# Row buffers and transfer order at the start of a fused attention and recurrence kernel: sixteen buffers for the first batch, nine for the second

**Trace summary.** How to read it: one execution, slowest core, us unless ns; L and a number is a source line. 1 busy time by engine, 2 the same in 40 slices (tenths; PEclk the granted TensorE clock), 3 DMA queues, 4 the chain that set the end, 5 groups by cost and what they waited for, 6 DMA issues and landing times.

```text
span 3330.5 us, 90138 instructions; the slowest of 8 cores (3316.8 to 3330.5 us)
## 1 busy us (share of the span) xinstructions
PE 3231.2 (97%) x29360; PEld 2481.4 (75%) x29360; DVE 2036.8 (61%) x5710; ACT 1448.7 (43%) x3233; POOL 426.8 (13%) x394
## 2 busy tenths in 40 slices
PE   4899999999999999999999999999899999999996
PEld 3677777777777777777777777777588888888842
DVE  4566666666666666666666666654455555555457
ACT  3445445445445445445445544544433232322243
POOL 3111111111111111111111111100000000000012
PEclk9999999999999999999999999999999999999998
DMA  8966777776777776677666565552522223222349
GB/s 208 212 170 155 179 172 158 182 168 163 179 167 160 181 163 165 178 168 167 156 164 174 149 167 152 147 166 79 178 80 68 83 80 76 74 77 74 102 158 297
DMA packets 406235, 499.37 MB, mean 150 GB/s; under 512 B 298848, under 2 KB 331616, under 8 KB 395296
## 3 DMA queue, kind: packets, MB, share of 16 engines
q1 hardware_dynamic: 397248, 459.91, 51.8%
q0 software_dynamic: 8416, 33.56, 6.3%
q10 hardware_dynamic: 128, 0.13, 0.0%
HBM read 390.64 MB, written 77.73 MB: 141 GB/s over the span
## 4 chain that ended last, share of the span: by engine, by line
PE 92%; DMA 5%; DVE 1%; SPq 1%; issue 1%; ACT 0%; POOL 0%; DVEq 0%; ACTq 0%; POOLq 0%
PE PB L1257 23%; PE PA L1158 23%; PE PB L1112 7%; PE PA L1097 7%; PE PA L1310 7%; PE PA L1326 7%; PE PB L1310 3%; PE PB L1326 3%; PE PA L1177 3%; PE PB L1280 3%; DMA y<-x1r 2%; DMA xs<-xg 1%; PE PB L1237 1%; PE PB L1189 1%; PE PB L1212 1%; PE PB L1200 1%
## 5 line engine op out<-in xcount | busy, mean ns | idle before, releaser
L1001 ACT ACTIVATE ex<-PA 128x512 bf16<-128x512 f32 (+13 forms) x1792 | 750.7, 423 | 1139.5 <-PE PA L1097 1137.5
L1257 PE MATMUL PB<-wb,lnf 128*128 128x256 bf16 x7168 | 932.1, 273 | 10.0 <-DVE va L798 9.3
L1158 PE MATMUL PA<-lnf,wb 128*128 128x512 bf16 (+1 forms) x4096 | 923.1, 353 | 0.1
L1257 PEld LDWEIGHTS PB<-wb,lnf 128*128 128x128 bf16 x7168 | 643.9, 98 | 78.9 <-issue 11.6
L1158 PEld LDWEIGHTS PA<-lnf,wb 128*128 128x128 bf16 x4096 | 395.2, 98 | 238.5 <-issue 1.5
L1097 PE MATMUL PA<-qb,kf 128*128 128x512 bf16 (+13 forms) x1792 | 513.4, 293 | 4.8 <-ACT ex L1001 4.6
L551 POOL TENSOR_SCALAR lnb<-xs,nm,rs 128x1024 bf16<-128x1024 f32 x219 | 261.2, 1193 | 1607.3 <-ACT rs L911 1607.3
L798 DVE CAST va<-PB 128x256 bf16<-128x256 f32 x896 | 376.4, 420 | 77.7 <-PE PB L1257 75.1
L1112 PEld LDWEIGHTS PB<-ex,va 128*65 128x65 bf16 x3584 | 306.3, 112 | 121.3 <-issue 1.4
L1112 PE MATMUL PB<-ex,va 128*65 128x256 bf16 (+13 forms) x3584 | 386.0, 230 | 0.6 <-ACT avs L922 0.5
L817 DVE CAST kf<-PA 128x512 bf16<-128x512 f32 (+1 forms) x512 | 316.4, 618 | 102.9 <-PE PA L1158 90.9
(11 more groups left out here) (188 smaller groups left out, 4070.8 us busy)
## 6 DMA issues: line engine op xcount, KB each, us to landing
xs<-xg SPq DMA_DIRECT2D x251, 512.0 KB, 4.8
wb<-wscr SPq DMA_DIRECT2D x60, 2048.0 KB, 8.5
xs<-xm SPq DMA_DIRECT2D x32, 512.0 KB, 3.8
x1d<-xs SPq DMA_DIRECT2D x32, 512.0 KB, 2.7
x1r<-x1d SPq DMA_DIRECT2D x32, 512.0 KB, 6.8
y<-x1r SPq DMA_DIRECT2D x32, 512.0 KB, 7.2
wscr<-wb SPq DMA_DIRECT2D x4, 2048.0 KB, 15.1
rbt<-rd SPq DMA_DIRECT2D x64, 128.0 KB, 4.0
```

What stands on the lines that cost most here:

```text
L1001: sc.activation(sub3(ex[A % NEX], 512 * pl + vs, [256, 2], [1, 256 - vs]), sub3(SP2[pl], vs, [256, 2], [1, 256 - vs]), AF.Exp, scale=1.0 / ...
L1158: mm = te.matmul(k_bank(u, k)[:, 0:w], wb[u % 2][:, 256 * dmc + 128 * hl:256 * dmc + 128 * (hl + 1)], lnf[b % 2][:, 2048 * dmc + 512 * g4: ...
L1257: mm = te.matmul(VP[G % 2], lnf[b % 2][:, 2048 * dmc + 128 * i:2048 * dmc + 128 * (i + 1)], wb[u % 2][:, 2048 + 256 * dmc:2048 + 256 * (dm ...
```

**Starting point.**

- median time of 3 runs: 3333.89 us
- lowest of them: 3330.62 us
- profiled execution, its own time: 3332.13 us
- its span, slowest core: 3330.5 us
- spans of the 8 cores: 3316.8 to 3330.5 us
- TensorE busy: 3231.2 us, 97%
- VectorE busy: 2036.8 us, 61%
- ScalarE busy: 1448.7 us, 43%
- GpSimd busy: 426.8 us, 13%
- HBM read, written: 390.64 MB, 77.73 MB

**Reference program.**

```python
x = x + layernorm(attention(layernorm(x), w_q, w_k, w_v, w_u, b_u))
x = x + layernorm(ffn(layernorm(x), wf, uf, bf, wi, ui, bi, wc, uc, bc, wo, uo, bo, in_c))

def attention(x):                      # causal, 16 heads of 64
    q, k, v = x @ w_q, x @ w_k, x @ w_v    # q and k scaled by 1/sqrt(64)
    att = softmax(where(causal, q @ k.T, -inf))
    return (att @ v) @ w_u + b_u

def ffn(x):                            # a scan over the 16 batches
    def step(c, xt):
        ft = sigmoid(xt @ wf.T + c @ uf.T + bf)
        it = sigmoid(xt @ wi.T + c @ ui.T + bi)
        gt = tanh(xt @ wc.T + c @ uc.T + bc)
        return ft * c + it * gt, None
    c_final, _ = lax.scan(step, in_c, x)
    return tanh(x @ wo.T + c_final @ uo.T + bo)
```

**Patch.**

- Row buffers. Before, tiles 4 to 8 had five buffers of their own (`xw`) and all others shared four (`xs`). After, the 16 tiles of the first batch have a buffer each: four `xs`, five `xw`, seven `xl` laid over the second half of `lnf`, which is written from the second batch's first transpose on. The second batch goes round nine of them, `xs` and `xw`; from tile 32 on there are four again. Each buffer has one semaphore.
- The second batch's tiles 16 to 19 leave group 0. `ln_steps` puts tiles 16 to 31 at G = 15 + 11(z - 16)//5, or 15 to 48, where tiles 20 to 31 had been at 14 to 47.
- Order. Loads 0 to 3 go first; loads 4 to 7 wait until the keys' weights of quad 0 have landed, loads 8 to 15 until the values' weights have. GpSimd casts these two once tile 2 has landed, and the weights of queries and turned keys once tile 7 has and tiles 0 to 5 are applied. Quad 1's casts move from GpSimd's step 4 to its steps 8 and 9, and loads 16 to 18 and 19 to 24 follow behind the landing of its values' and its turned keys' weights.

```diff
--- before.py
+++ after.py
@@ -45,8 +45,18 @@
 
 def ln_steps():
 
-    return {max(4 * TS * (z // 16 - 1) + 7 * (z % 16) // 2 - 4, TS + 3 * (z - 20)): z
-            for z in range(20, NZ)}
+    return {max(4 * TS * (z // 16 - 1) + 7 * (z % 16) // 2 - 4, TS + 1 + 11 * (z - 16) // 5): z
+            for z in range(16, NZ)}
+
+
+def x_slot(z):
+
+    return z if z < 16 else (z - 16) % 9 if z < 32 else z % 4
+
+
+def x_prior(z):
+
+    return [y for y in range(z) if x_slot(y) == x_slot(z)]
 
 
 def sub4(a, off, d1, d2, d3):
@@ -154,8 +164,10 @@
     exl = at("exl", 192, BF16)
     xw = [at(f"xw{i}", 1024, F32, o_wu + 4096 * i) for i in range(XW)]
 
+    xl = [at(f"xl{i}", 1024, F32, o_lnf1 + 4096 * i) for i in range(7)]
+
     def xt(z):
-        return xw[z - 4] if 4 <= z < 4 + XW else xs[z % 4]
+        return (xs + xw + xl)[x_slot(z)]
 
     def ln_out(z):
         return lnr[z // 16 % 2][z % 16 - 14] if z % 16 >= 14 else lnb[z % 4]
@@ -241,8 +253,7 @@
         s_lfe = sem("s_lfe")
         s_ladd = sem("s_ladd")
         s_cf = {n: sem("s_cf_" + n) for n in FFN}
-        s_x = [sem(f"s_ldx{i}") for i in range(4)]
-        s_xw = [sem(f"s_xw{i}") for i in range(XW)]
+        s_x = [sem(f"s_ldx{i}") for i in range(16)]
         s_tp = sem("s_tp")
         s_tev = sem("s_tev")
         s_tr = [sem(f"s_tr{i}") for i in range(4)]
@@ -306,21 +317,18 @@
         SETUP = 5
 
         def x_landed(eng, z):
-            if 4 <= z < 4 + XW:
-                eng.wait_ge(s_xw[z - 4], 16)
-            else:
-                eng.wait_ge(s_x[z % 4], 16 * (1 if z < 4 else (z - 4 - XW) // 4 + 2))
+            eng.wait_ge(s_x[x_slot(z)], 16 * (len(x_prior(z)) + 1))
 
         blk = E(nc.Block())
 
         @blk.sync
         def _(sp):
             def load_x(z):
-                if z >= 4 + XW:
-                    sp.wait_ge(s_ap, z - 3 if z >= 8 + XW else z - 7)
+                if z >= 16:
+                    sp.wait_ge(s_ap, x_prior(z)[-1] + 1)
                 b, j = divmod(z, 16)
                 sp.dma_start(out=xt(z), in_=xg[b, 128 * j:128 * (j + 1), :]
-                             ).then_inc(s_xw[z - 4] if 4 <= z < 4 + XW else s_x[z % 4], 16)
+                             ).then_inc(s_x[x_slot(z)], 16)
 
             def transpose_ln(z):
                 b, j = divmod(z, 16)
@@ -419,7 +427,13 @@
                              ).then_inc(s_x1r[f % 8], 16)
 
 
-            for z in range(4 + XW):
+            for z in range(4):
+                load_x(z)
+            sp.wait_ge(s_wck[0], 16)
+            for z in range(4, 8):
+                load_x(z)
+            sp.wait_ge(s_wcv[0], 16)
+            for z in range(8, 16):
                 load_x(z)
             sp.dma_start(out=mtab, in_=masks_d).then_inc(s_small, 16)
             sp.dma_start(out=bgate, in_=bgate_d).then_inc(s_small, 16)
@@ -437,15 +451,20 @@
                         sp.wait_ge(s[(u - 1) % 2], 16 * ((u - 1) // 2 + 1))
                     sp.dma_start(out=wscr[u - 1], in_=wb[(u - 1) % 2]
                                  ).then_inc(s_wst[(u - 1) % 2], 16)
-                if G < 16 - XW:
-                    load_x(4 + XW + G)
-                if 10 <= G < 14:
-                    transpose_ln(6 + G)
-                    load_x(10 + G)
+                if G == 9:
+                    sp.wait_ge(s_wcv[1], 16)
+                    for z in range(16, 19):
+                        load_x(z)
+                if G == 11:
+                    sp.wait_ge(s_wct[1], 16)
+                    for z in range(19, 25):
+                        load_x(z)
                 if G - 5 in at_step:
                     z = at_step[G - 5]
                     transpose_ln(z)
-                    if z + 4 < NZ:
+                    if z + 9 < 32:
+                        load_x(z + 9)
+                    elif z >= 28 and z + 4 < NZ:
                         load_x(z + 4)
                 if i == 6 and 1 <= a <= 64:
                     broadcast_row(a - 1)
@@ -525,7 +544,6 @@
                     gp.dma_start(out=wb[u % 2][:, 2048 * k:2048 * (k + 1)], in_=src[u]
                                  ).then_inc(done[u % 2], 16)
 
-            cast_w(0)
             gp.wait_ge(s_setup, 1)
             gp.affine_select(out=identb, in_=identb, compare_op=ALU.not_equal,
                              fill=1.0, base=0, pattern=[[-1, 128]], channel_multiplier=1
@@ -565,15 +583,21 @@
                 gp.tensor_scalar(l2b[w % 2], x1t[w % 2], lrs[w % 2][:, 0:1],
                                  lnmr[w % 2][:, 0:1], ALU.mult, ALU.add).then_inc(s_l2a, 1)
 
+            gp.wait_ge(s_x[2], 16)
+            cast_w(0, (0, 1))
             for z in range(PRE):
                 apply_ln(z)
+            gp.wait_ge(s_x[7], 16)
+            cast_w(0, (2, 3))
             at_step = ln_steps()
             for G in range(END + TS):
                 A, i = G - TS, G % TS
-                if G < TS:
+                if PRE + G < 16:
                     apply_ln(PRE + G)
-                if G == 4:
-                    cast_w(1)
+                if G == 8:
+                    cast_w(1, (0, 1))
+                if G == 9:
+                    cast_w(1, (2, 3))
                 if G - 3 in at_step:
                     apply_ln(at_step[G - 3])
                 if G in (TS + 1, 2 * TS + 1):
@@ -635,7 +659,7 @@
 
             def ln_first(z):
                 x_landed(ve, z)
-                if 4 <= z < 16:
+                if 4 <= z < 36:
                     ve.wait_ge(s_ap, z - 3)
                 chain(ve.bn_stats(bnb[z % 4][:, 0:6], xt(z)[:, 0:512]))
 
```

**After the run.** The edit hardly moved the run time (-0.38%).

| | before | after |
|---|---|---|
| median time of 7 executions | 3333.89 us | 3322.04 us |
| lowest | 3330.62 us | 3314.36 us |
| profiled execution, own time | 3332.13 us | 3323.49 us |
| span, slowest core | 3330.5 us | 3321.9 us |
| spans of the cores | 3316.8 to 3330.5 us | 3305.2 to 3321.9 us |

The ratio is 0.9962, with a 95% interval of 0.9951 to 0.9972: 9 to 16 us of 3333.89 us, 12.7 us in the middle. It is clear of noise and far inside 2%. The ratios leave out executions in which one die ran at a lower clock, while the ranges and medians hold them; where too few others are left, no ratio is given.

What follows compares the result with a forecast made beforehand. From about 85 us on TensorE is nearly always busy, so only the start, where it waits for row tiles, can move. 3333 us less 18 saved plus 3 given back makes 3318 us, between 3301 and 3334.

Steps and rivals of the forecast that it cites:

- The hole in the transfers: First group: 70 GB/s from 40 us on, as buffers were not free; sixteen buffers remove it, 18 us less.
- The last tile of the batch: First batch's loading: 12.6 MB at 233 GB/s, 54 us, plus 3 us for hand-overs; landing near 57 us, not 75.
- Casts put behind the row tiles: First group: the second quad's casts, behind the last row tiles, no longer share engines with them; part of the 18 us.
- Some 3 us are given back: Behind the first group: second quad's first step may wait for casts, four second-batch tiles move there; 3 us lost.
- The stall in the third quad: Third quad: query product comes 47.1 us after the one before, the next 35.9 us; costs 11 us in both kernels.
- the first term: First group: the 18 us saved because the last row tile lands near 57 us, not 75.
- The strongest way to the other side: VectorE waits for second-batch tiles held behind casts; TensorE stops twice, some 14 us each; 3343 us, no chance of its own.

**Why the forecast was right, and which step of it missed.**

The forecast was 3318 us (3301 to 3334), from 18 us saved in the first group, 3 us given back behind it, and a stall in the third quad taken as the same 11 us in both kernels. The time went from 3333.89 to 3322.04 us, ratio 0.9962 (0.9951 to 0.9972), or 12.7 us. The range held it, and the direction was right. One term of the sum was wrong.

In what follows, the query product of a quad is the one group of 16 matrix products that TensorE runs once a quad (L1177 in the kernel before); its start serves as a milestone, given as the median of the eight cores.

**The main cause of the gain is the sixteen row buffers, together with the second batch's tiles leaving group 0.** With four recycled buffers, transfers fell to 70 GB/s from 40 to 50 us, and the load that followed shared the engines with quad 1's casts and took 24.70 us. With a buffer for each tile 342 GB/s moved in that stretch, TensorE's wait of 14.3 us for tile 14 or 15 fell to 0.2 us, and quad 0's query product came at 57.8 us in the median core, not at 78.4. The sixteen buffers alone, put into the kernel before, brought that product to 61.0 us, but the time only to a ratio of 0.9985 (0.9975 to 0.9996), since VectorE then had to wait in group 0 for tiles 16 to 19: 26.1 us from quad 0's product to quad 1's, against 16.4 us with those tiles moved out (there the second batch has nine buffers too) and 18.8 us with them moved out, four buffers for the second batch and the new order. The third part, the order of loads and casts, is worth nothing that can be measured: with it undone the ratio was 0.9968 (0.9953 to 0.9982).

**Point by point.**

- *The hole in the transfers costs the first group some 18 us.* Right. The product of quad 0 came 20.6 us earlier. The last tile of the batch was forecast to land at 57 us; VectorE took its first statistics at 52.06 us without a wait. It landed sooner since the engines moved 267 to 342 GB/s from 30 to 50 us, and not the 233 GB/s of the busy stretch that the forecast took. With that, waiting for tiles is no longer what sets the group's pace: TensorE was at work for 9.31, 8.95 and 9.75 of each 10 us from 30 to 60 us, and VectorE for 9.01 of those from 40 to 50. That fits with 5 us in landing giving under 3 us more in the milestone, though no run tells it apart.
- *Casts put behind the row tiles no longer share the engines with them, which is part of the gain.* This was not needed. With quad 1's casts back at GpSimd's step 4 and no load held, 298 to 335 GB/s moved from 30 to 50 us and quad 0's product came at 59.2 us. With all loads queued early, the casts beside them cost 1.4 us at that product, and the time is the same.
- *Some 3 us are given back while quad 1 starts.* Right in size: 1.9 us from quad 0 to quad 1 and 1.1 us from quad 1 to quad 2, by the medians.
- *The stall in the third quad stays as it is.* This is the step that failed. It was read off as 47.1 minus 35.9 us, 11 us in both kernels, and carried over, with no look at what sets its length. From quad 2 to quad 3 the median core took 46.6 us before and 52.8 us after; against 36.0 us for a quad without a stall, the term grew from 10.6 to 16.8 us. Of these 6.2 us the first term, 2.6 us too small, hid a part. That the sum was off by no more than 2.3 us is thus in part luck: two errors of opposite sign.
- *The strongest way to the other side, VectorE held in program order for row tiles of the second batch.* VectorE was held in program order, but by another transfer. In the slowest core it waited 9.0 us in all for row tiles and 19.0 us for the broadcast of the softmax row sums. The 3343 us named for this case leave out the 3 us given back: 3318 and two stops of 14 us make 3346.

**Why the stall grew.** Normalizing a finished quad needs a row of reciprocal sums, which ScalarE had sent to HBM at 117.8 us. The broadcast of that row, 128 KB, stands in SyncE's stream behind transposes, row loads and a 2 MB store of bf16 weights. SyncE reached it at 133.25 us and it landed 21.56 us later. VectorE waited 19.0 us for it (9.6 to 25.1 us by core, 4.8 to 10.8 us in the kernel before), and with it the evictions that TensorE needs. With the row broadcast from ScalarE's queue and nothing else changed, the quad took 39.4 us, not 52.8; the same edit in the kernel before took it from 46.6 to 38.3 us. So it is one stall in both kernels, and its cause is the place of a small urgent transfer in a full queue. Split by the traces, the row's way from ScalarE's sending it off to its landing took 27.5 us before (mean of the cores; 20.9 us until SyncE issued it, 6.7 us to land) and 34.2 us after (18.6 and 15.6 us). The quad takes that way plus 17.3 to 19.4 us in every core of both kernels. So the growth is in the landing: 5.8 to 7.2 us by core before, 12.1 to 21.6 us after.

A part of this is the 2 MB store. The change moved the transpose and the row load that had stood between store and broadcast, so the store went out 17.1 to 27.0 us ahead of the broadcast before, and 0.4 to 2.5 us ahead after. With the store alone moved behind the broadcast the quad took 45.0 us; on the same chip, with the store ahead of it and the casts of the first group in their old order, it took 52.2 us. But the landing took 11.6 us even so (7.0 to 19.1 us), not 6.7, so the store is not all of it; what else makes the landing longer is open. The time until the issue belongs to the transposes and row loads that hold SyncE: with four buffers for the second batch, and so fewer loads ahead, it fell from 18.6 to 11.9 us while the landing stayed at 16.5 us. The quad then took 47.5 us, but VectorE waited longer for row tiles, and there was no gain in time (0.9973, 0.9961 to 0.9985). With the row on ScalarE's queue the two parts were 8.2 and 12.8 us, and 3.4 us of the stall were left.

The Trainium skill, in "DMA: Bandwidth & Descriptors", section "Issuing engines are not separate DMA queues", says that DMAs issued by ScalarE, SyncE or GpSimd run on the same 16 engines and interleave, and that issuing from several engines saves only the sequencer's time, "which is usually small relative to the DMA itself". The trace agrees with the first half: from ScalarE's queue the 128 KB row took 13.17 us to land in the slowest core in those busy microseconds, twice the 6.5 us of the kernel before. It doesn't agree with the second here: the issue came 18.6 us after the row had been sent off on SyncE and 8.2 us on ScalarE (means of the cores), and these 10.4 us are not small beside the 12.8 us that the transfer then took.

**What to carry to other kernels.**

When a kernel waits for input at its start, look for the stretch in which transfers are slow while buffers are full (here 70 GB/s among stretches of 250), and give every early tile its own buffer over memory that is written only later; then see that no tile of the next batch stands in program order inside the group that was sped up. Before carrying a later stall over as a constant, find which transfer ends it and what stands ahead of that transfer in its queue: a change of the steps of other work can move a bulk transfer right ahead of it, as it did here. A small transfer that an engine waits for in order belongs on a queue without bulk transfers.

**What the runs showed of the hardware.**

- A sequencer that issues transposing DMAs can be held by them for long. In the kernel before, core 5, one at 130.51 us held SyncE for 1.22 us, where the DMA share was 0.00 (130 to 132 us), and one at 139.17 us for 13.67 us, where it was 1.09 (139 to 153 us). In the kernel after three held it for 21.98 us, at a share of 1.07.
- The 16 engines moved 342 GB/s into one core from 40 to 50 us, with row loads and casts in flight together, and 194 GB/s from 100 to 150 us, at a share of 1.14, with transposes among them.
- The same broadcast of 128 KB landed in 6.5 us behind a transpose and a row load, with the store 22 us ahead of it, and in 21.56 us right behind the 2 MB store (slowest cores). By core it was 5.8 to 7.2 us and 12.1 to 21.6 us. From ScalarE's queue in the changed kernel it was 8.1 to 18.4 us.
- After a stall TensorE comes back at its lower clock. In the kernel before, core 5, it had waited 8.6 us for VectorE when it resumed at 164.86 us, and its windows around that (columns as above) read:

```profile
155.00:160.00 5.00, 1.23 (x15) 1.00 (x13) 0.00 (x0) 0.56 (x2) 0.00 (x0) 0.93 1.20 266
160.00:165.00 5.00, 0.14 (x1) 0.14 (x2) 1.95 (x3) 0.00 (x0) 0.00 (x0) 0.50 1.14 341
165.00:170.00 5.00, 4.67 (x29) 3.41 (x28) 2.90 (x10) 0.99 (x5) 1.19 (x1) 0.55 0.45 154
```

The granted clock is 0.50 and 0.55, the level of 1.2 GHz, and the group of eight value matmuls that takes 0.87 us elsewhere takes 1.88 us. At the lower level each such group costs 1 us more. That this is part of why a quad with a VectorE wait of 8.7 us is 11 us longer is an estimate; no run tells it apart.
